# x1's tokens through memory as 16-bit planes, and one pipeline stage more ahead of the FFN

### Which function is being tuned?

```python
h = layernorm(x) * (1 + ca) + sa
q, v = h @ Wq.T, h @ Wv.T
state = decay_scan(v, decay)                    # along the tokens
y = layernorm(q * state) * gamma + beta
x = x + ga * ((y * silu(h @ Wg.T)) @ Wo.T)      # x1
h = layernorm(x) * (1 + cb) + sb                # m
y = square(relu(h @ W_fc.T)) @ W_proj.T
for _ in range(5):                              # mem starts at 0
    reset = mem - 1 > 0
    mem = 0.9 * mem + y - reset
    spikes += mem - 1 > 0
x = x + gb * spikes / 5
```

### What was edited?

x1 takes y's way to tokens for tiles 2 to 15: ScalarE and GpSimd copy its planes, a transfer writes them out, and a transposing transfer brings them into the token buffer that y uses too. A stage O = 2 is put between A and B: in slot s the output product and x1 are those of tile s+2, the statistics, normalising and splitting of m those of tile s+1, and A, X and S move one tile further ahead. The instructions ahead of slot 0 keep their number of tiles, and slot 0 is written out for each engine with the attention of tile 2 and of tile 3. Tile 2 of y is normalised by tokens and turned back; tile 15 of y and m no longer is.

```diff
@@ -202,7 +203,7 @@
             if not isinstance(value, int) or value > 0:
                 engine.wait_ge(semaphore, value)
-        S, X, A, B, E = 4, 3, 2, 1, -1
+        S, X, A, O, B, E = 5, 4, 3, 2, 1, -1
...
                 slot(s, s % RING)
-        FIRST = {"x": 2, "y": 2, "m": 1}
+        FIRST = {"x": 2, "y": 3, "m": 1}
+        OUT_FIRST = 2
         TILE = {"x": X, "m": B, "y": A}
...
@@ -226,27 +228,23 @@
         VV = pair[0]
         BACK = {("x", 0): (1, pair[1]), ("x", 1): (2, pair[1]), ("y", 0): (3, pair[1]), ("m", 0): (4, pair[1]),
-                ("y", 1): (5, drive), ("y", NT - 1): (6, pair[1]), ("m", NT - 1): (7, pair[1])}
+                ("y", 1): (5, drive), ("y", 2): (6, drive)}
...
+        def x1_bits(r, j):
+            return x1[:, r, :, :].bitcast(U16).rearrange("q h (p c j) -> q j h c p", c=C, j=2)[:, j, :, :, :]
+
+        def planes_free(engine, k, t):
+
+            if k == "y":
+                wait(engine, planes_out, 16 * (t - FIRST["y"]))
+                wait(engine, x1_planes_out, 16 * (t - 1 - OUT_FIRST))
+            else:
+                wait(engine, planes_out, 16 * (min(t + 2, NT) - FIRST["y"]))
+                wait(engine, x1_planes_out, 16 * (t - OUT_FIRST))
+
+        x1_planes = nc.dram_tensor("x1_planes", [2 * D, T], U16, kind="Internal").ap()
         y_planes = nc.dram_tensor("y_planes", [2 * D, T], U16, kind="Internal").ap()
         stat_rows = {k: nc.dram_tensor(f"stat_rows_{k}", [2, T], F32, kind="Internal").ap() for k in "xym"}
...
+            def x1_to_memory(t):
+
+                n = t - OUT_FIRST
+                wait(sp, x1_tok_in, 16 * n)
+                sp.wait_ge(x1_planes_ready, H * n + H)
+                sp.dma_start(x1_planes.rearrange("(k p j) t -> p k (j t)", k=H, j=2),
+                             planes.rearrange("p h j t -> p h (j t)")).then_inc(x1_planes_out, 16)
+
+            def x1_to_tokens(t):
+
+                n = t - OUT_FIRST
+                sp.wait_ge(stats_ready["y"], min(t + 2, NT))
+                sp.wait_ge(stats_ready["m"], t)
+                sp.wait_ge(x1_planes_out, 16 * n + 16)
+                sp.dma_start_transpose(y_tok.rearrange("p c d -> p c d").bitcast(U16), x1_planes)\
+                    .then_inc(x1_tok_in, 16)
...
                     wait(sp, h_lo_ready, s + X)
-                elif live(s, B + 1):
-                    wait(sp, x1_ready, s + B)
+                elif live(s, O + 1):
+                    wait(sp, x1_ready, s + O)
                 if live(s, S):
                     load_tokens(s + S, (p + S) % 2)
                 if live(s, X):
                     load_h(s + X)
-                if starts(s):
-                    sp.wait_ge(x1_ready, s + B)
-                if live(s, B + 1):
-                    load_channels(s + B + 1, (p + B + 1) % 2)
-                if starts(s):
-                    statistics_out("x", s + X)
-                    statistics_in("x", s + X)
-                if live(s, A) and not goes_back("y", s):
+                if live(s, O + 1):
+                    wait(sp, x1_ready, s + O)
+                    load_channels(s + O + 1, (p + O + 1) % 2)
+                if live(s, A):
                     planes_to_memory(s + A)
+                if live(s, B):
+                    statistics_out("m", s + B)
+                if live(s, A):
                     planes_to_tokens(s + A)
-                if live(s, B) and not goes_back("m", s):
-                    statistics_out("m", s + B)
-                if live(s, B) and not goes_back("m", s):
+                if live(s, B):
                     statistics_in("m", s + B)
-                if live(s, A) and not goes_back("y", s):
+                if live(s, O):
+                    x1_to_memory(s + O)
+                if live(s, A):
                     statistics_out("y", s + A)
                     statistics_in("y", s + A)
                 if live(s, E):
                     store(s + E, (p + E) % RING)
+                if live(s, O):
+                    x1_to_tokens(s + O)
                 if live(s, S):
                     statistics_out("x", s + S)
                     statistics_in("x", s + S)
...
+            def x1_upper_plane(s):
+                planes_free(pool, "x1", s + O)
+                pool.wait_ge(x1_ready, s + O + 1)
+                nc.gpsimd.tensor_copy(plane(1), x1_bits((s + O) % RING, 1)).then_inc(x1_planes_ready, 1)
+
...
             def slot(s, p):
                 if live(s, 0):
                     for k in range(2):
                         low(s, k)
-                if live(s, A) and not goes_back("y", s):
+                if live(s, A):
                     upper_plane(s)
+                if live(s, B):
+                    inverse_std("m", s + B)
                 if live(s, 0):
                     for k in range(2, 4):
                         low(s, k)
-                if live(s, B):
-                    inverse_std("m", s + B)
+                if live(s, O):
+                    x1_upper_plane(s)
                 if live(s, 0):
                     low(s, 4)
...
+            def x1_to_planes(s):
+                planes_free(act, "x1", s + O)
+                act.wait_ge(x1_ready, s + O + 1)
+                nc.scalar.activation(plane(0), x1_bits((s + O) % RING, 0), ACT.Copy).then_inc(x1_planes_ready, 1)
+
...
-                if live(s, 0):
                     hidden(s, 2)
-                if live(s, A) and not goes_back("y", s):
+                if live(s, A):
                     y_to_planes(s)
                 if live(s, 0):
                     hidden(s, 3)
                     hidden(s, 4)
                 if live(s, A):
                     gating(s)
+                if live(s, O):
+                    x1_to_planes(s)
...
+                t = s + (S if k == "x" else TILE[k])
                 if k == "x":
-                    t, b = s + S, (p + S) % 2
-                    wait(dve, xt_in[b], 16 * (t // 2 + 1) if isinstance(t, int) else (t - b) * 8 + 16)
-                    chunk = lambda c: xt[:, b, c, :]
+                    wait(dve, xt_in[t % 2], 16 * (t // 2 + 1))
+                    chunk = lambda c: xt[:, t % 2, c, :]
                 elif k == "y" and not goes_back("y", s):
-                    wait(dve, y_tok_in, 16 * (s + A - FIRST["y"]) + 16)
+                    dve.wait_ge(y_tok_in, 16 * (t - FIRST["y"]) + 16)
+                    chunk = lambda c: y_tok[:, c, :]
+                elif k == "m" and t >= OUT_FIRST:
+                    dve.wait_ge(x1_tok_in, 16 * (t - OUT_FIRST) + 16)
...
+                if s == 1:
+                    z_low(s)
+                if live(s, A):
+                    wait(dve, z_lo_ready, s + O + 1)
+                    q_times_state(s, p)
+                if live(s, B):
+                    stats_of("m", s)
+                    stats_settled("m", s)
+                    moments_of("m")
+                if live(s, E) and s > 1:
+                    spike_pass(s, 2)
                 if live(s, E):
-                    spike_pass(s, 1)
-                if starts(s):
-                    stats_of("x", s - 1, 1)
-                if live(s, A) and not starts(s):
-                    scan(s, p, [0])
-                if live(s, B) and not last_z:
-                    z_low(s)
-                if live(s, A) and not starts(s):
-                    scan(s, p, [1])
-                if starts(s):
-                    stats_settled("x", s - 1)
-                    moments_of("x")
-                if live(s, A):
-                    wait(dve, z_lo_ready, s + B + 1)
-                    q_times_state(s, p)
-                if live(s, E):
-                    spike_pass(s, 2)
                     spike_pass(s, 3)
-                if live(s, B):
+                if live(s, O):
                     attn_residual(s, p)
                 if live(s, E):
                     spike_pass(s, 4)
-                if live(s, B):
-                    stats_of("m", s, p)
-                    stats_settled("m", s)
-                    moments_of("m")
-                if live(s, E):
                     last_residual(s, p)
                 if ends(s):
                     last_hidden(s)
                 if live(s, X):
                     centre("x", s, p, 0)
                     centre("x", s, p, 1)
+                if live(s, A):
+                    stats_of("y", s)
+                if live(s, X):
                     scale("x", s, 0)
                     scale("x", s, 1)
-                if live(s, S):
-                    stats_of("x", s, p)
-                if live(s, A):
-                    stats_of("y", s, p)
-                if live(s, S):
-                    stats_settled("x", s)
-                    moments_of("x")
                 if live(s, A):
                     stats_settled("y", s)
                     moments_of("y")
+                if live(s, S):
+                    stats_of("x", s)
+                    stats_settled("x", s)
+                    moments_of("x")
```

(272 more changed lines are left out.)

133 lines of the change are left out of this document (68 added, 65 removed).

### Where does the old version spend its time?

The page is one execution under the profiler, slowest core; times in us unless marked ns, Lnnn a source line. Parts: engine busy times, 40 slices in busy tenths (PEclk is TensorE's granted clock), DMA queues, the critical chain, the costliest instruction groups (busy, mean ns, idle before and its releaser), DMA issues.

```text
span 600.8 us, 7345 instructions
## 1 busy us (share of the span) xinstructions
PE 585.7 (97%) x2585; PEld 470.5 (78%) x2585; DVE 512.2 (85%) x858; ACT 396.9 (66%) x563; POOL 313.2 (52%) x245
## 2 busy tenths in 40 slices
PE   8989999999999999999999999999999999999995
PEld 7866777888888888788888887788888878888873
DVE  5688679999898998989898996989999898857366
ACT  4343858767666776767677685677767677567470
POOL 2573745727374573746457474745736373443350
PEclk8989999999999999999999999999999999999998
DMA  8423443353543544464354434434444534020000
GB/s 342 161 93 106 106 96 151 90 191 106 181 108 103 175 109 169 106 201 103 101 179 103 158 106 167 119 102 182 102 172 106 175 94 118 2 71 0 36 35 35
DMA packets 58420, 73.00 MB, mean 122 GB/s; under 512 B 40464, under 2 KB 40464, under 8 KB 58128
## 3 DMA queue, kind: packets, MB, share of 16 engines
q1 hardware_dynamic: 58096, 71.75, 38.8%
q10 hardware_dynamic: 288, 0.79, 0.3%
HBM read 50.34 MB, written 15.37 MB: 109 GB/s over the span
## 4 chain that ended last, share of the span: by engine, by line
PE 78%; DVE 12%; DMA 4%; POOL 2%; issue 2%; ACT 1%; SPq 0%; DVEq 0%; ACTq 0%
PE drive L1073 26%; PE fc_ps L1035 24%; PE pair L1035 22%; PE pair L1042 3%; DVE spikes L795 1%; DMA hidden_f<-w_mod 1%; DVE state L803 1%; DVE z_lo L848 1%; DVE by_token L784 1%; PE pair L1053 1%; DMA rows_y<-stat_rows_y 1%; DMA rows_m<-stat_rows_m 1%; PE fc_ps L1190 1%; DVE stats_y L738 1%; POOL var_eps_y L419 1%
## 5 line engine op out<-in xcount | busy, mean ns | idle before, releaser
L428 POOL TENSOR_TENSOR sq_lo<-hidden_f,sq_hi 128x512 fp32r<-128x512 f32 x111 | 184.9, 1673 | 171.4 <-ACT sq_hi L551 171.4
L540 ACT ACTIVATE hidden_f<-fc_ps 128x512 f32<-128x512 f32 x128 | 75.2, 588 | 43.5 <-PE fc_ps L1035 43.1
L1073 PE MATMUL drive<-sq_hi,proj_hi 128*128 128x512 f32 x256 | 101.9, 398 | 1.8 <-POOL sq_lo L428 1.1
L1035 PE MATMUL fc_ps<-m_hi,fc_hi 128*128 128x512 f32 x256 | 101.7, 397 | 0.5 <-ACT hidden_f L540 0.5
L1073 PE MATMUL drive<-sq_lo,proj_hi 128*128 128x512 f32 x256 | 101.5, 397 | 0.0
L1035 PE MATMUL fc_ps<-m_hi,fc_lo 128*128 128x512 f32 x256 | 101.5, 397 | 0.0
L1073 PE MATMUL drive<-sq_hi,proj_lo 128*128 128x512 f32 x256 | 101.5, 396 | 0.0
L551 ACT ACTIVATE sq_hi<-hidden_f 128x512 fp32r<-128x512 f32 x128 | 80.6, 630 | 3.7 <-DVE hidden_f L867 0.2
L1035 PE MATMUL fc_ps<-m_lo,fc_hi 128*128 128x512 f32 x256 | 80.9, 397 | 0.0
L547 ACT ACTIVATE hidden_f<-hidden_f 128x512 f32<-128x512 f32 x124 | 78.3, 633 | 3.9
L1035 PE MATMUL pair<-h_hi,qvg_hi 128*128 128x512 f32 x176 | 71.4, 405 | 0.5 <-DVE state L803 0.4
(11 more groups left out here) (126 smaller groups left out, 1056.6 us busy)
## 6 DMA issues: line engine op xcount, KB each, us to landing
xt<-x_tok SPq DMA_DIRECT2D x16, 512.0 KB, 5.3
xc<-x_ch SPq DMA_DIRECT2D x16, 512.0 KB, 6.9
out_ch<-x SPq DMA_DIRECT2D x15, 512.0 KB, 6.1
h<-x_ch SPq DMA_DIRECT2D x14, 512.0 KB, 6.1
rows_x<-stat_rows_x SPq DMA_DIRECT2D x14, 512.0 KB, 4.3
rows_m<-stat_rows_m SPq DMA_DIRECT2D x14, 512.0 KB, 4.1
y_planes<-by_token SPq DMA_DIRECT2D x13, 512.0 KB, 2.8
rows_y<-stat_rows_y SPq DMA_DIRECT2D x13, 512.0 KB, 4.4
```

What stands on the lines that cost most here:

```text
L428: nc.gpsimd.tensor_tensor(sq_lo[:, k, :], sq[:, k % SQ, :], sq_hi[:, k, :].bitcast(F32), ALU.subtract).then_inc(sq_lo_ready, 1)
L540: nc.scalar.activation(relu[:, k % RELU, :], half(fc_ps, k % 2), ACT.Relu).then_inc(relu_ready, 1)
L1035: last = nc.tensor.matmul(out, w[:, columns:columns + P], x, start=i == 0, stop=i == n - 1)
L1073: last = nc.tensor.matmul(half(drive, j), w[:, k, j * P:(j + 1) * P], x[:, k, :], start=k == 0 and i == 0, stop=k == F - 1 and i == 2)
```

### How fast was the old version?

| what | value |
|---|---|
| time, median of 3 runs | 602.54 us (601.15 to 603.67) |
| profiled execution, time | 602.58 us |
| its span | 600.8 us |
| TensorE (PE) busy | 585.7 us, 97% |
| VectorE (DVE) busy | 512.2 us, 85% |
| ScalarE (ACT) busy | 396.9 us, 66% |
| GpSimd (POOL) busy | 313.2 us, 52% |
| 16 DMA engines, main queue | 38.8% of their span |
| mean granted TensorE clock | 0.992 |

### Did it help?

The kernel now needs 8.4% more time.

The changed kernel takes 653.98 us (median of 4 runs, 650.99 to 657.24) against 603.11 us before in the same series: 1.084 times as long (95% interval 1.076 to 1.091). The profiled execution took 653.26 us, its span is 651.5 us.

A forecast was written before the change was run, and what follows sets the result against it. The prediction took TensorE to bound the kernel through all the middle tiles. 602.5 - 18 (TensorE work) + 5 (given back in 13 slots) + 3 (slot 0) = 592.5; it predicted 592 us, range 583 to 602.

The forecast's parts named there:

- TensorE is the bound before, and x1's transposes and one turning back cost 18 us of it: TensorE, middle tiles: 14 transpose blocks at 1.2 us go, 17 us, plus one block of turning back, 1 us: 18 us saved.
- the 1.2 us foreseen: TensorE, each slot: one block of 8 transposes costs 1.12 us plus a slower restart; the slot falls from 35 to 33.8 us.
- a wait or two: ScalarE: its new copy stands ahead of x's modulation and may wait; with VectorE's stretching, some slots take about 34.2 us.
- 0.4 us in 13 slots: Middle slots: VectorE, stretched by GpSimd's copy, and ScalarE's waits give back 0.4 us a slot, 5 us in all.
- The clock was taken as 1.00 throughout: TensorE, 224 to 260 us: granted clock of 1.00 before the change; the sum has no term for a lower clock.
- VectorE near its limit, stretched by GpSimd: Middle slots: VectorE's 32.4 us of work fills 96% of 33.8 us; GpSimd's copy may stretch what runs beside it.
- 0.6 us a slot was allowed: VectorE, each slot: 0.6 us more work from running beside GpSimd's copy, so it paces some slots at about 34.2 us.
- Slot 0 with two tiles' attention, 3 us: Slot 0: VectorE gets an estimated 10 us more; TensorE work moved there is saved in slots 13 and 14; unevenness costs 3 us.
- The rival, x1's round trip ending late and the time at 625 us: Shared buffers: late second round trip stalls VectorE 2.5 us in 13 slots, slot 36.7 us; no own chance, slower overall 0.10.

### Why was the prediction wrong?

The main cause of the 8.4% (50.7 us of span): in each of the ten middle slots (a slot is one turn of the pipeline) TensorE waits 2.8 to 3.7 us, 30.3 us in all, ahead of the products of hidden chunk 7, until ScalarE has taken the relu of chunk 5 out of the same half of the PSUM tile. That relu stands in ScalarE's order behind the modulation of x, as it did before, when it was done 1.6 us early in the slot looked at. Now VectorE's scaling of x, which feeds the modulation, ends later, and TensorE comes to chunk 7 sooner. Around such waits TensorE's clock fell to half, seven stretches in the ten slots, which cost 15.4 us. With 29.0 us more of idle time and 15.4 us lost to the clock, less 11.1 us of TensorE work that is gone, the ten slots are 33.3 us longer; start and end add 17.4 us.

Experiments on a second chip bear this out. With one of the two copies of x1's planes left out and the orders left as they were, the wait stayed and the middle slot took 38.5 and 38.6 us there, against 38.3 on the first chip with both copies. Putting the relu of chunk 5 ahead of the modulation took it to 35.4 us; moving y's statistics behind x's scaling took it to 35.6 us; both together to 35.1 us, and the kernel to 619.7 us, 1.009 times the kernel before on the same chip.

Point by point:

- **TensorE is the bound before, and x1's transposes and one turning back cost 18 us of it: held in the main.** With both orders mended and GpSimd's copy of x1 left out, a slot took 34.1 us against 34.9 before. That is 0.9 us of the 1.2 us foreseen, seen across two chips. The whole kernel so changed took 608.0 us against 614.2 before on its own chip, 6.1 us less, not 18.
- **ScalarE's new copy ahead of x's modulation causes "a wait or two", priced with VectorE's stretching at 0.4 us in 13 slots: the step that failed, wrong in its cause and far too small.** With that copy left out the kernel still took 651.6 us with the same wait in every slot. ScalarE had 2.31 us to spare behind the copy in the slot looked at. What was on the chain was the order: which instruction stands behind which. The change had put y's statistics, which depend on a transfer, between the two halves of x's normalising. It also took x1's transposes and one of the project steps out of what TensorE does ahead of chunk 7, so TensorE came there 2.4 us sooner in the slot, and the relu 1.9 us later. The prediction read neither order against the other. It treated the slot as a sum of work per engine (5 us given back), where it was a chain through three engines (33.3 us lost in ten slots).
- **The clock was taken as 1.00 throughout: wrong.** 30.7 us of the ten slots ran at half of it, a loss of 15.4 us that no term of the sum had. With y's statistics moved the wait in the same place was 1.5 to 2.2 us a slot and the clock stayed at 1.00 over the ten slots; with 2.6 us or more, as in the changed kernel and with either copy left out, it fell in seven to nine of them.
- **VectorE near its limit, stretched by GpSimd: the mechanism held, and it decides once the order is mended.** 0.6 us a slot was allowed. With both orders mended VectorE had 33.3 us of work in 35.1 us, against 32.1 in 34.9 before; without GpSimd's copy of x1 it had 32.2 us, and the slot fell by 1.1 us and the kernel by 11.7 us. So the transposes taken off TensorE are paid for on VectorE, by the copy that brings the planes.
- **Slot 0 with two tiles' attention, 3 us: too small.** Start and end together cost 17.4 us (25.6 more, 8.2 less). In the start TensorE is idle 18.1 us against 5.7 before, and 12.0 us of it are two waits for a relu in slot 1. The longer of them, 6.7 us ahead of chunk 4, is the longest of the kernel: ScalarE stands 10.7 us for tile 3's y, whose statistics rows arrive late, with the relu of chunk 2 in line behind it. It was in all six experiments, at 5.3 to 7.2 us. No run changed this part alone, so how much of the 17.4 us hangs on it stays open.
- **The rival, x1's round trip ending late and the time at 625 us: did not happen.** VectorE's waits name no transfer of x1's planes. The statistics that waited were y's, 6.5 us in four places. The time went further to that side by another way.

Left open: why the kernel before takes 614 us on the second chip and 603 on the first, and what the changed kernel itself takes there. The two experiments that left the wait alone took 652 and 656 us on it.

### What carries over to other kernels?

When TensorE is the bound, work taken off it lets it arrive sooner at whatever it next needs. So go through each engine's written order and ask for every PSUM buffer what stands ahead of the instruction that frees it. A reader of a PSUM buffer that TensorE wants back should stand ahead of work that waits for others, and an instruction that waits for a transfer does not belong in the middle of a chain. Price a copy on an engine with room also by what it does to its neighbour: here 2 us of GpSimd cost VectorE, the next bound, 1.2 us a slot.

### What did the runs show of the hardware?

- The two centring instructions of a slot, with both inputs in SBUF (the memory that the engines share), took 1.28 us with no GpSimd instruction beside them (both orders mended and the copy left out), 2.39 us beside one that reads SBUF, and 4.00 us beside two in a row. It is not always VectorE that pays: in the kernel before, GpSimd's low part began 0.13 us behind the centring in each of the ten slots, the centring still took 1.28 us, and the low part took 3.5 us, where two others in the same slot took 1.29 and 1.72. The residual with one input in PSUM took 1.41 us both beside the copy and without it. The Trainium skill, "SBUF — State Buffer", section "Who interferes with whom", states the rule: a VectorE instruction with two SBUF inputs contends with a GpSimd instruction that reads SBUF, and one with at most one SBUF input, outside the modes that use both port pairs, does not. The traces agree, with 2.39 and 4.00 us against 1.28 for the first and 1.41 us in both cases for the second.
- Single TensorE waits of 2.8 to 6.7 us in a stream that was otherwise full came in 9 of 12 cases with a stretch of 3.4 or 6.8 us at 1.2 GHz that reached beyond the wait; waits of 1.5 to 2.2 us in the same place came with none. The Trainium skill, "TensorE: Matmul & The Clock Gate", section "HAM oscillation — how this bites in real kernels", tells of a kernel whose waits for transfers drop the clock again and again; here the waits were for ScalarE, and the dips came likewise.
- The transposing transfer of x1's planes took 6.7 us from issue to landing (median of 14), that of y's planes 4.6 us (median of 13), the same size and form.
